# One fused transformer chain: lists of their own for the ramp and the tail, and ScalarE evicting the probabilities of 24 early heads

**Trace summary.** How to read it: one execution, slowest core, us unless ns; L and a number is a source line. 1 busy time by engine, 2 the same in 40 slices (tenths; PEclk the granted TensorE clock), 3 DMA queues, 4 the chain that set the end, 5 groups by cost and what they waited for, 6 DMA issues and landing times.

```text
span 1070.7 us, 24518 instructions
## 1 busy us (share of the span) xinstructions
PE 974.8 (91%) x6556; PEld 830.5 (78%) x6556; DVE 768.7 (72%) x2331; ACT 751.2 (70%) x1795; POOL 639.7 (60%) x630
## 2 busy tenths in 40 slices
PE   3478799999999999999999999999999999999863
PEld 2357788878888888888788888888887888877742
DVE  4266758787887878687878878786878788775322
ACT  1252576969697887969696978879696969786421
POOL 2473655686666667576866666675768666652212
PEclk8576899999999999999999999999999999999975
DMA  4498465563747365555647473755556474721100
GB/s 151 87 299 210 130 167 175 158 178 119 209 125 204 129 169 181 131 172 145 183 122 204 127 204 128 172 181 133 167 150 177 124 203 127 214 87 58 41 12 10
DMA packets 162426, 159.62 MB, mean 149 GB/s; under 512 B 22284, under 2 KB 155316, under 8 KB 162388
## 3 DMA queue, kind: packets, MB, share of 16 engines
q1 hardware_dynamic: 162388, 159.17, 52.2%
HBM read 121.27 MB, written 4.24 MB: 117 GB/s over the span
## 4 chain that ended last, share of the span: by engine, by line
issue 30%; POOL 27%; PE 17%; SPq 10%; DMA 6%; DVE 5%; ACT 3%; POOLq 1%; DVEq 0%; ACTq 0%
POOL bias L1232 19%; SPq L385 10%; DMA bias<-in_fside 5%; PE mid_ps L677 4%; PE mid_ps L540 3%; PE pt_ps L535 2%; PE end_ps L540 2%; POOL k_lo L1247 2%; POOL x1T_lo L1252 2%; PE mid_ps L547 2%; PE pre_ps L547 1%; PE ctx_ps L624 1%; POOL rsp L1243 1%; POOL resid L1260 1%; ACT probs L840 1%
## 5 line engine op out<-in xcount | busy, mean ns | idle before, releaser
L1232 POOL TENSOR_TENSOR bias<-bias,mask_add 128x512 f32<-128x512 f32 x256 | 331.0, 1314 | 57.7 <-DMA bias<-in_fside 55.3
L840 ACT ACTIVATE probs<-bias,nmax 128x256 f32<-128x256 f32 x512 | 255.0, 500 | 83.6 <-DVE nmax L1052 80.9
L1052 DVE CUSTOM_DVE_ANT_0 bias<-sc_ps,bias 128x256 f32<-128x256 f32 x512 | 191.2, 417 | 67.8 <-PE sc_ps L598 62.7
L1064 DVE COPY probsT<-pt_ps 128x512 f32<-128x512 f32 x256 | 175.4, 685 | 49.1 <-PE pt_ps L535 49.0
L535 PE MATMUL pt_ps<-ident,probs 128*128 128x128 f32 x1024 | 161.7, 282 | 26.3 <-DVE probsT L1064 19.9
L535 PEld LDWEIGHTS pt_ps<-ident,probs 128*128 128x128 f32 x1024 | 125.2, 145 | 51.4 <-issue 29.6
L598 PE MATMUL sc_ps<-k_pad,q_stack 128*128 128x256 f32 x512 | 120.1, 333 | 8.9 <-DMA k_pad<-k_lo 8.8
L813 ACT ACT_TABLE_LOAD x95 | 121.9, 1283 | 8.9 <-DVE u L1180 6.1
L540 PE MATMUL mid_ps<-x3T,wi 128*128 128x256 f32 x512 | 121.2, 379 | 1.6 <-ACT x3T L813 1.6
L677 PE MATMUL mid_ps<-woe,hT 128*128 128x256 f32 x512 | 120.2, 379 | 0.0
L677 PE MATMUL mid_ps<-w,hT 128*128 128x256 f32 x512 | 119.5, 381 | 0.6 <-ACT hT L813 0.6
(11 more groups left out here) (183 smaller groups left out, 1907.2 us busy)
## 6 DMA issues: line engine op xcount, KB each, us to landing
bias<-in_fside SPq DMA_DIRECT2D x128, 512.0 KB, 4.0
wi<-in_Wi SPq DMA_DIRECT2D x16, 1024.0 KB, 7.2
woe<-in_Woe SPq DMA_DIRECT2D x16, 1024.0 KB, 5.3
q_stack<-q_hi SPq DMA_DIRECT2D x64, 128.0 KB, 3.9
q_stack<-q_lo SPq DMA_DIRECT2D x64, 128.0 KB, 4.1
k_pad<-k_hi SPq DMA_DIRECT2D x128, 64.0 KB, 3.4
k_pad<-k_lo SPq DMA_DIRECT2D x128, 64.0 KB, 3.1
x_in<-in_x SPq DMA_DIRECT2D x16, 256.0 KB, 2.7
```

Source lines behind the costliest of these rows:

```text
L840: act.activation(probs[:, h % 4, t, :], bias[:, h // 2 % RING, h % 2, t, :], ACT.Exp, bias=nmax[:, h % 4, t:t + 1], scale=-1.0, accum_out= ...
L1052: dve.tensor_tensor_reduce(b, sc_ps[h % 2][:, t, :], b, -1.0, BIG, ALU.add, ALU.min, nmax[:, h % 4, t:t + 1]).then_inc(s["maxed"], 1)
L1064: dve.tensor_copy(probsT[:, slot % (2 * QUADS)], pt_ps[:]).then_inc(s["turned_sb"], 1)
L1232: pool.tensor_tensor(b, b, mask_add[:], ALU.add).then_inc(s["masked"], 1)
```

**Old kernel.**

| what | before |
|---|---|
| time, median of 3 | 1075.62 us (1072.05 to 1076.99) |
| profiled execution | 1072.55 us, its span 1070.7 us |
| busy share of the span | TensorE 91%, VectorE 72%, ScalarE 70%, GpSimd 60% |
| TensorE busy and mean granted clock, 0 to 20 us | 7.60 us, 1.00 |
| the same, 20 to 40 us | 8.76 us, 0.61 |
| the same, 60 to 80 us | 17.69 us, 0.87 |
| the same, 95 to 110 us | 15.00 us, 0.62 |
| the same, 110 to 130 us | 14.05 us, 0.74 |
| TensorE busy, 200 to 900 us (clock 1.00) | 687.35 us of 700 |
| TensorE busy, 950 to 980 us (clock 1.00) | 29.36 us of 30 |
| the same, 980 to 1000 and 1000 to 1020 us (clock 1.00) | 18.05 and 17.93 us of 20 each |
| the same, 1020 to 1040 us (clock 0.78) | 10.44 us of 20 |
| DMA share, 20 to 40 / 60 to 80 / 80 to 95 us | 0.22 / 0.90 / 0.94 |
| first score matmul starts | 43.0 us |
| first matmul of block 0's `rb` of batch 0 (end of its attention) | 104.74 us |

**Computes.**

```python
# block 0: attention with a bias and a mask, modulated by a time embedding
emb = silu(sin_emb(timestep)) @ W_ada + b_ada; scale, shift = split(emb)
x = ln(src) * (1 + scale) + shift
q, k, v = x @ Wq + bq, x @ Wk + bk, x @ Wv + bv            # 16 heads of 16
scores = where(mask, -inf, q @ k.T / 4 + attention_bias)   # bias: B x 16 x 256 x 256
x = x + (softmax(scores) @ v) @ Wo + bo
x = x + gelu2((ln(x) * g2 + beta2) @ W1 + b1) @ W2 + b2    # 256 -> 1024 -> 256
# block 1: one of 8 experts by sequence
x = ln(gelu(x @ Wi[e] + bi[e]) @ Wo1[e] + bo1[e] + x) * gamma[e] + beta[e]
# block 2: two modulated whole-matrix norms around two 256 x 256 products
o = silu(scale * layer_norm(x) + shift) @ W_in + b_in
x = silu(scale * layer_norm(o) + shift) @ W_out + b_out + x
# block 3: an adapter of 64, one of 16 expert matrices, and a row norm
h = gelu(x @ down + db) @ We[d] + be[d] + de[d]
out = ln(h @ up + ub + x) * g + b
```

**Change tried.** The slots now serve the loop's iterations alone. What comes ahead of and behind the loop is run from explicit lists, `HEAD` and `TAIL`, one for each engine, of stages with their batch (and head). In the lists ScalarE does the `turn` eviction of all 16 heads of batch 0 and of heads 0, 2, 4, ..., 14 of batch 1 (24 heads); VectorE did these before. ScalarE also makes the high part of W1, which VectorE made before, and VectorE keeps the low part. The loads of weights are cut into smaller groups, each with a counter of its own, and waited for where they are first used; W1 and the conditioning weights are loaded at the start. The copies that stack q and k for the scores are separate stages (`sq`, `sk`), the q part waiting for q alone; the store of the rows and `c0` come earlier. In the tail, batch 15's remaining stages are interleaved with those of 13 and 14 in a new order. The arithmetic inside the loop is unchanged.

```diff
-            for it in range(first, last + 1):
-                iteration(it)
+            listed(HEAD[engine])
             with eng.Fori(last + 1, B + first) as it:
...
-            for it in range(B + first, B + last):
-                iteration(it)
+            listed(TAIL[engine])
...
+HEAD = {
+    "SP": [
+        "w_1 w_c rows0 l_bias:0.0 l_xin:0 l_bias:0.1 l_xin:1 l_ep:0 l_cols:0 l_rows:0 l_bias:0.2 sq0:0 sk0:0",
+        "l_bias:0.3 l_cols:1 sk1:0 l_bias:0.4 sq1:0 l_bias:0.5 l_bias:0.6 l_rows:1 l_xin:2 l_bias:0.7",
+        "l_mask:0 sq0:1 l_bias:1.0 w_o l_mask:1 sk0:1 l_bias:1.1 l_bias:1.2 sk1:1 l_woe:0 l_cols:2 sq1:1",
+        "l_wi:0 l_bo:0 l_bias:1.3 l_cols:3 w_2 l_bias:1.4 l_bias:1.5 l_bias:1.6 l_bias:1.7 l_xin:3 sq0:2",
...
+    "PE": [
+        "ada ada2 trp:0 q:0 k:0 c1 v:0 c2 b1 c3 next:0.0 next:0.1 trp:1 next:0.2 turn:0.0 next:0.3 turn:0.1",
+        "next:0.4 turn:0.2 next:0.5 next:0.6 turn:0.3 next:0.7 turn:0.4 q:1 turn:0.5 pv0:0 next:0.8 next:0.9",
+        "turn:0.6 k:1 turn:0.7 next:0.10 next:0.11 turn:0.8 v:1 next:0.12 turn:0.9 turn:0.10 next:0.13",
+        "next:0.14 turn:0.11 pv1:0 turn:0.12 next:0.15 turn:0.13 pv2:0 next:1.0 turn:0.14 next:1.1 turn:0.15",
+        "rb:0 next:1.2 pv3:0 next:1.3 wo:0 turn:1.0 turn:1.1 next:1.4 turn:1.2 turn:1.3 next:1.5 trp:2",
...
+    "ACT": [
+        "trp:0 w1h q:0 k:0 c1 c2 next:0.0 trp:1 next:0.1 turn:0.0 next:0.2 turn:0.1 next:0.3 turn:0.2",
+        "next:0.4 turn:0.3 next:0.5 turn:0.4 next:0.6 q:1 turn:0.5 next:0.7 turn:0.6 next:0.8 turn:0.7 k:1",
+        "next:0.9 turn:0.8 next:0.10 turn:0.9 next:0.11 turn:0.10 next:0.12 turn:0.11 next:0.13 turn:0.12",
+        "next:0.14 turn:0.13 next:0.15 turn:0.14 turn:0.15 rb:0 next:1.0 next:1.1 turn:1.0 next:1.2 next:1.3",
...
+    "DVE": [
+        "lnp:0 cc np:0 split_qkv trp:0 c0 q:0 k:0 split_w1 lnp:1 vpad:0 np:1 next:0.0 next:0.1 next:0.2 trp:1",
+        "next:0.3 next:0.4 next:0.5 next:0.6 next:0.7 c3 q:1 next:0.8 next:0.9 next:0.10 k:1 next:0.11",
...
+TAIL = {
...
+    "PE": [
...
+        "win:13 tr3:14 turn:15.12 next:15.15 pv2:15 turn:15.13 e0:14 st2:13 e1:14 turn:15.14 e2:14 e3:14",
+        "turn:15.15 wout:13 pv3:15 rb:15 h0:14 wo:15 h1:14 down:13 h2:14 exp:13 tr2:15 h3:14 tr5:13 f0:15",
+        "up:13 f1:15 f2:15 f3:15 tr4:14 g0:15 g1:15 st1:14 g2:15 g3:15 tr3:15 win:14 e0:15 e1:15 st2:14 e2:15",
+        "e3:15 h0:15 h1:15 wout:14 h2:15 down:14 h3:15 exp:14 tr5:14 up:14 tr4:15 st1:15 win:15 st2:15",
+        "wout:15 down:15 exp:15 tr5:15 up:15",
...
-            def stack(b, t):
-                if isinstance(b, int) and b == 0:
-                    sp.wait_ge(s["consts_p"], 2)
-                at(sp, "lo_done", b)
+            def stack_q(b, t):
+                at(sp, "lo_done", b, 1)
...
+            def stack_k(b, t):
...
+                at(sp, "lo_done", b)
...
+            def w1_high():
+
+                act.wait_ge(s["w_1"], 4 * DMA)
+                for c, tile_ in enumerate(w1_in):
+                    for k in range(DT):
+                        line(w1[0][:, k, c * D:(c + 1) * D], tile_[:, k, :], ACT.Identity, 0.0,
+                             vec[:, VG2 + k:VG2 + k + 1], "w1_high")
+
+            def evacuate(batch, h):
+                at(act, "turned", batch, h + 1)
+                at(act, "pv_done", batch, QUADS * (h // QUADS - 1))
+                act.activation(probsT[:, h % (2 * QUADS)], pt_ps[:], ACT.Copy).then_inc(s["turned_sb"], 1)
...
                     for k in range(DT):
-                        dve.tensor_scalar(w1[0][:, k, cut], tile_[:, k, :], vec[:, VG2 + k:VG2 + k + 1], None, ALU.mult)\
-                            .then_inc(s["split"], 1)
-                        pro_split[0] += 1
-                        dve.wait_ge(s["split"], pro_split[0])
+                        dve.wait_ge(s["w1_high"], DT * c + k + 1)
```

More of the change, by code:

```diff
@@ L28 @@
 RING = 4
-EXP_LEAD = 1
-SCORE_LEAD = 2
-MASK_LEAD = 4
+EXP_LEAD, SCORE_LEAD, MASK_LEAD = 1, 2, 4
 QUADS = 4
@@ L48 @@
         ["l_xin", "l_bias"],
-        ["l_cols", "w_end"],
+        ["l_cols"],
         ["l_bias"],
@@ L52 @@
         ["l_mask", "l_bias"],
-        ["l_l3", "w_bias", "l_bo"],
-        ["l_bias", "w_mid"],
+        ["l_l3", "l_bo"],
+        ["l_bias"],
         ["l_ep", "l_woe"],
-        ["l_bias", "stack0"],
+        ["l_bias", "sq0", "sk0"],
         [],
@@ L60 @@
         ["l_bias"],
-        ["stack1", "l_rows"],
+        ["sq1", "sk1", "l_rows"],
         ["l_bias", "l_out"],
@@ L70 @@
         ["next", "trp", "turn", "f0", "f1", "pv0"],
-        ["next", "c1", "turn", "f2", "tr4", "q"],
+        ["next", "turn", "f2", "tr4", "q"],
         ["turn", "f3", "next"],
-        ["next", "turn", "c2", "k"],
+        ["next", "turn", "k"],
         ["next", "st1", "g0", "g1", "turn"],
@@ L76 @@
         ["turn", "tr3", "next"],
-        ["next", "v", "b1", "e0", "turn", "wout", "e1"],
+        ["next", "v", "e0", "turn", "wout", "e1"],
         ["down", "next", "turn"],
@@ L80 @@
         ["next", "e3", "turn"],
-        ["tr5", "c3", "up", "next", "turn"],
+        ["tr5", "up", "next", "turn"],
     ],
@@ L89 @@
         ["f1", "next"],
-        ["tr4", "next", "c1", "q"],
+        ["tr4", "next", "q"],
         ["f3", "next"],
@@ L94 @@
         ["win", "k", "next"],
-        ["tr3", "u2", "c2", "next"],
+        ["tr3", "u2", "next"],
         ["next", "e1"],
@@ L101 @@
     "DVE": [
-        ["c0", "turn", "next"],
+        ["turn", "next"],
         ["next", "turn", "wo"],
         ["next", "lnp", "turn", "h1", "n2", "vpad", "np"],
-        ["turn", "split_qkv", "tr2", "next"],
+        ["turn", "tr2", "next"],
         ["h3", "trp", "turn", "next"],
@@ L111 @@
         ["next", "g1", "turn", "s2"],
-        ["k", "g3", "split_w1", "u2", "turn", "next"],
+        ["k", "g3", "u2", "turn", "next"],
         ["next", "turn"],
@@ L115 @@
         ["next", "turn"],
-        ["next", "rinv", "turn", "up", "c3"],
+        ["next", "rinv", "turn", "up"],
         ["turn", "next", "nf", "rb"],
@@ L131 @@
         ["next", "k", "u2"],
-        ["next"],
+        ["neg", "next"],
         ["next", "g3"],
@@ L149, with order_of @@
 LAG = {"pre": -1, "att": 0, "mid": 1, "end": 2}
-ONCE = {"start": -1, "once": 0}
 LATER = {"SP": {"l_wi": 1, "l_rows": -1}, "PE": {"pv2": 1, "h0": 1}, "ACT": {}, "DVE": {"rb": -1}, "POOL": {}}
+HEADS = ("next", "turn", "l_bias")
+HEAD = {
[8 rows of a table added]
+    ],
[15 rows of a table added]
+    ],
+    "ACT": [
[9 rows of a table added]
+    ],
+    "DVE": [
[10 rows of a table added]
+    ],
+    "POOL": [
[7 rows of a table added]
+    ],
+}
+TAIL = {
+    "SP": [
+        "l_bias:15.4 l_wi:14 l_bias:15.5 l_bias:15.6 l_bo:14 l_bias:15.7 l_ep:14 l_cols2:13 l_woe:14 l_wi:15",
+        "l_cols2:14 l_l3:13 l_woe:15 l_ep:15 l_l3:14 l_bo:15 l_out:13 l_l3:15 l_cols2:15 l_out:14 l_out:15",
+    ],
[10 rows of a table added]
+    ],
+    "ACT": [
[4 rows of a table added]
+    ],
+    "DVE": [
[6 rows of a table added]
+    ],
+    "POOL": [
[3 rows of a table added]
+    ],
+}
+def order_of(stage_a, stage_b):
+    found = set()
+    for part in (HEAD, TAIL):
+        names = " ".join(part["PE"]).split()
+        for b in range(B - 1):
+            first, second = f"{stage_a}:{b}", f"{stage_b}:{b + 1}"
+            if first in names and second in names and names.index(first) < names.index(second):
+                found.add(b)
+    return found
 TWO_PI = 2.0 * math.pi
@@ L297, in build @@
         end_ps = bank("end_ps", [P, 2, S])
-        names = """settled w_cond w_cond2 w_vec w_qk w_v w_1 split w_rows w_mid w_end w_id consts_v consts_p
+        names = """settled w_cond w_cond2 w_vec w_qk w_v w_1 w1_high split w_rows w_o w_2 w_gb w_io w_ad w_ln w_c1 w_c2 w_c3 w_id
+        consts_v consts_p zeroed
         pro_v pro_a pro_p rows_out boe_out
@@ L347, in k_tiles, with drive, listed @@
             return w.rearrange("(k p) n -> p k n", p=P)
-        def drive(eng, engine, stages, of_head):
+        def drive(eng, engine, stages, of_head, lead):
             def lag(stage):
                 return LAG[PHASE_OF[stage]] + LATER[engine].get(stage, 0)
-            lags = [lag(stage) for slot in SCHEDULE[engine] for stage in slot
-                    if stage not in of_head and PHASE_OF[stage] in LAG] + [-1, 0]
+            lags = [lag(stage) for slot in SCHEDULE[engine] for stage in slot if stage not in HEADS] + [-1, 0]
             first, last = min(lags), max(lags)
-            def iteration(it):
+            def listed(rows):
+                for item in " ".join(rows).split():
+                    stage, _, number = item.partition(":")
+                    if stage in of_head:
+                        batch, h = number.split(".")
+                        of_head[stage](int(batch), int(h))
+                    elif number:
+                        stages[stage](int(number))
+                    else:
+                        stages[stage]()
+            listed(HEAD[engine])
```

(173 more changed lines are left out.)

21 lines of the change are left out of this document (4 added, 17 removed), and 49 rows, old and new, of tables (HEAD, TAIL).

**Estimate beforehand.** The prediction took TensorE to bound the loop as before, with only ramp and tail able to move: 1075.6 - 20 (ramp) - 6 (tail), about 1049 us, 8 times in 10 between 1032 and 1067.

**Outcome.** Change in run time: +1.6%.

The changed kernel took 1090.54 us (median of 4; 1087.80 to 1098.52) against 1074.94 us (median of 4) of the kernel before: the ratio is 1.0159, with a 95% interval of 1.0101 to 1.0217. It is slower, by 15.6 us. Its profiled execution took 1087.80 us, with a span of 1086.0 us.

The account below looks back on a forecast made before the run.

Parts of the forecast that it names:

- the change leaves the loop alone, so only the ramp and the tail can move: Loop, about 130 to 980 us: TensorE busy 98% at full clock, so no change in time was expected there.
- The ramp: Start to about 130 us: some 71 us lost; reordering ends batch 0's attention near 82 instead of 105, 20 us kept.
- the first scores: In the ramp: early x, spread weight loads and q stacked before k start them around 41 us instead of 43.
- The attention of batch 0: In the ramp: ScalarE needs 32 us for 16 heads, some 40 us with its projections and table loads.
- ScalarE's cost of a head: Batch 0: two exponentials, two accumulator reads and one eviction, 2 x 0.499 + 2 x 0.188 + 0.597 = 1.97 us.
- The tail: After the loop: running batch 13's last products after batch 15's attention saves perhaps 6 us.
- the latency behind batch 15: Last 31 us: a chain mostly of latency, with 13.85 us of TensorE work at clock 0.56, expected to remain.
- The way to a slower kernel that was named: Batches 0 and 1: longer in-order lists make ScalarE the brake, TensorE at half clock; about 1083 us; slower given 0.05.

**Why the prediction was wrong.**

The prediction was 1049 us (1032 to 1067), faster with a chance of 0.9. The kernel took 1090.54 us against 1074.94. The main cause is the place of VectorE's loop in its instruction stream: with 45 empty instructions put back ahead of the loop, and nothing else changed, the changed kernel took 1040.14 us, 50 us less and inside the forecast range, where the kernel before took 1076.75 us beside it.

- **The step that failed: "the change leaves the loop alone, so only the ramp and the tail can move".** The loop's stages are the same, but the lists took 45 instructions from VectorE's stream ahead of the loop, so that its body of 291 instructions begins behind 566 instead of 611. At each of the 11 jumps from the end of the body back to its start VectorE then stood 2.9 to 4.1 us with no releaser, ScalarE and TensorE waited for it, and an iteration took 63.64 us instead of 58.85: 52.7 us lost. The granted clock of TensorE, which fell to 0.59 behind one such stop, is a smaller part: the three iterations that kept 1.00 still took 63.19 us in the mean. The kernel before, with its loop moved by 211 empty instructions and none of the change, shows the same stall (63.57 us an iteration, 1130.10 us in all).
- **What stays open of the cause.** That the stall is a fetch of instructions is inferred from the queue that carries them, 59 packets in 700 us against 6. Three places were tried: 566 and 822, which lies 256 further, had the stall, 611 had not. Why was not shown: the profile gives no instruction addresses. An estimate from the two lines of 256 instructions that the Trainium skill gives in "Advanced Engine Details and Errata", ISA Cache: a body of 291 fits into two lines from 222 of 256 places (512 - 291 = 221) and straddles three from the other 34, so that about one shift in eight lands badly. Counted from the program's first instruction alone, neither 566 nor 611 would straddle three lines; the estimate fits the runs only if 168 to 201 further instructions (or that and a multiple of 256) stand ahead of them, which no run shows.
- **The ramp was right, its size too small.** Forecast were 20 us, with batch 0's attention ending near 82 us instead of 105. At the same matmul (the first of `rb`) it ended at 79.64 us instead of 104.74, and by batch 3 the gain was 29.5 us. The path there was not the forecast one, and that the end came so near is partly luck, since two misses of 6 to 8 us offset each other: the first scores were to start at 41 us and started at 47.4, later than the 43.0 of before, because TensorE's list has the conditioning products and the shift of b1 ahead of them, and their last 64 matmuls took 13.18 us, at a granted clock of 0.58 from 34 to 41 us and of 0.50 (1.2 GHz) from 41 to 48. In the chain of waits of the changed kernel (start us, us, what):

```profile
34.41 13.18 PE mid_ps L661 x64
47.59 0.63 PE sc_ps L727 x2
...
79.64 0.66 PE mid_ps L656 x4
```

- The attention of batch 0 then took 32.2 us instead of the 40 forecast, about what its heads alone were reckoned at (32 us). ScalarE's cost of a head was right (0.503, 0.193 and 0.594 us where 0.499, 0.188 and 0.597 were read off).
- **ScalarE's evictions were a small part of the gain.** With the 24 evictions back on VectorE, and its loop again behind 611 instructions, the kernel took 1046.54 us: 6.4 us slower than with them on ScalarE. In its profiled execution batch 3's attention ended 8.5 us later, of which 4.1 us stand ahead of the first eviction, so that about 4.4 us are left to them. Even so the kernel gained 20.6 us by batch 3: that goes with the rest of the lists (the order of loads and stages, W1's high part on ScalarE), whose parts no run separated.
- **The tail was about right.** Forecast were 6 us. Between the ends of attention of batches 14 and 15 it gained 5.1 us. From there to the end the changed kernel took 87.5 us, 2.9 less than before, and with the 45 empty instructions 90.9 us, 0.5 more: the latency behind batch 15 stayed, as forecast. Which of the reordered stages bring the 5.1 us was not tried.
- **The way to a slower kernel that was named did not occur.** ScalarE as the brake was to give the ramp's gain back and 10 us more (1083 us, where those terms add up to 1080 with the tail's 6 us gained and to 1086 without). The time came near that number by another road: the ramp kept its gain, and the loop lost more.

**What to carry to other kernels.**

Count the instructions of an engine's loop body, with its waits and register instructions, before calling a loop unchanged: adding or removing code ahead of it moves its place, and that can cost more than the edit. A stall before the loop's first instruction, once per iteration, with no releaser and with packets on the instruction queue, is its mark; empty instructions in a stretch where the engine waits anyway are a cheap test, and here they were the cure (45 of them moved the end of batch 0's attention by 0.3 us). Judge a change of the ramp by the loop's period before and after, not by the total alone.

**What the runs showed of the hardware that was not expected.**

- At the jumps back of the changed kernel's loop VectorE stood 2.9 to 4.1 us, and behind three of the eleven a further 1.8 to 2.2 us some instructions later. An iteration was 4.78 us longer (63.64 against 58.86 us with 45 empty instructions ahead of the loop), since ScalarE and TensorE then waited for VectorE.
- A stop of 2.6 us of TensorE, in a loop that without these stops is busy 98% of the time, was followed by granted clocks of 0.59 and 0.84 in the next two stretches of 3 us, down from 1.00 (2.4 GHz); with the stop gone, 250 to 259 us ran at 1.00 throughout. Three of the eleven iterations kept 1.00 in spite of stops of 1.6 to 2.3 us.
- The matmuls of the k projection took 0.28 us each with the evictions on ScalarE and 0.41 us with them on VectorE, ahead of any edited stage, and the first scores came 4.1 us apart. The granted clock of 25 to 28 us reads 1.00 in both, so that it does not tell them apart. The matmuls of the q projection just ahead took 0.41 us in both, where the clock of 22 to 25 us reads 0.53 with the evictions on ScalarE and 1.00 with them on VectorE. The cause stays open.
